# A quantised feed-forward, attention, feed-forward chain: VectorE's order in the first feed-forward, written out in place of a loop

**Profiler page.** One profiled execution on the slowest core, in us unless ns is written; L12 is line 12 of the kernel. 1 busy time (PEld: TensorE's weight loads), 2 busy tenths in 40 slices (PEclk: granted clock), 3 DMA queues, 4 the chain that ended last, 5 costly groups with the idle time before them and its releaser, 6 DMA issues.

```text
span 276.1 us, 5186 instructions
## 1 busy us (share of the span) xinstructions
PE 240.6 (87%) x1419; PEld 184.2 (67%) x1419; DVE 226.5 (82%) x609; ACT 179.1 (65%) x382; POOL 202.6 (73%) x274
## 2 busy tenths in 40 slices
PE   0592869999999999999999999979699899999995
PEld 0471537776877678978887776855368568667684
DVE  3877799999999967545879998768999898977883
ACT  2545467677867566665587877975658748747462
POOL 3666577978879997624667899536778898895682
PEclk9999599999999999999999999999799999999999
DMA  7700000000000000000000000000000110110103
GB/s 189 222 0 1 0 2 2 0 1 2 0 0 0 0 1 2 0 2 1 1 2 0 2 2 0 2 1 0 0 1 2 39 39 0 40 39 0 40 0 114
DMA packets 7422, 5.21 MB, mean 19 GB/s; under 512 B 294, under 2 KB 6630, under 8 KB 7398
## 3 DMA queue, kind: packets, MB, share of 16 engines
q1 hardware_dynamic: 6459, 4.38, 5.7%
q10 hardware_dynamic: 939, 0.56, 0.7%
HBM read 2.83 MB, written 2.10 MB: 18 GB/s over the span
## 4 chain that ended last, share of the span: by engine, by line
PE 39%; DVE 17%; POOL 17%; issue 16%; ACT 8%; DMA 1%; DVEq 0%; ACTq 0%; POOLq 0%
PE b_d L1262 8%; PE b_g L1213 5%; PE b_s L1303 4%; PE b_u L1223 3%; DVE hid L913 3%; POOL hq L502 3%; ACT xn L624 3%; POOL xq L476 2%; PE b_g L1237 2%; DVE h_ngrid L964 2%; PE b_x L1196 2%; PE b_d L1258 2%; DVE ffn_norm_stats L882 2%; PE b_g L1330 2%; PE b_u L1317 2%
## 5 line engine op out<-in xcount | busy, mean ns | idle before, releaser
L1213 PE MATMUL b_g<-wguT,xqT 128*128 128x352 f32 x128 | 46.2, 483 | 7.5 <-ACT hqT L692 4.3
L1262 PE MATMUL b_d<-wdT,hqT 128*128 128x128 f32 x372 | 50.5, 277 | 0.8 <-ACT hqT L692 0.7
L502 POOL TENSOR_TENSOR hq<-h_ngrid,h_nscale 128x352 f32<-128x352 f32 x63 | 48.2, 786 | 2.7 <-DVE h_ngrid L964 2.2
L483 POOL TENSOR_TENSOR h_v<-hid,h_inv 128x704 f32<-128x704 f32 x31 | 43.0, 1388 | 9.6 <-DVE h_inv L935 9.2
L1262 PEld LDWEIGHTS b_d<-wdT,hqT 128*128 128x128 f32 x372 | 45.8, 191 | 3.7 <-ACT hqT L692 0.8
L1223 PE MATMUL b_u<-wguT,xqT 128*128 128x352 f32 x128 | 45.2, 476 | 1.8 <-DVE hid L913 1.8
L692 ACT ACTIVATE hqT<-b_g 128x384 f32<-128x384 f32 x64 | 27.8, 487 | 13.1 <-PE b_g L1237 13.1
L1213 PEld LDWEIGHTS b_g<-wguT,xqT 128*128 128x128 f32 x128 | 22.4, 193 | 19.8 <-ACT hqT L692 7.2
L913 DVE TENSOR_TENSOR hid<-sg,b_u 128x704 f32<-128x704 f32 x32 | 27.8, 867 | 8.2 <-PE b_u L1223 6.8
L1223 PEld LDWEIGHTS b_u<-wguT,xqT 128*128 128x128 f32 x128 | 23.8, 196 | 15.5 <-DVE hid L913 4.3
L624 ACT ACTIVATE xn<-resid,ffn_norm_nmean_rstd,ffn_norm_rstd 128x128 f32<-128x128 f32 (+1 forms) x64 | 26.8, 483 | 8.1 <-POOL ffn_norm_nmean_rstd L449 8.1
(11 more groups left out here) (124 smaller groups left out, 472.5 us busy)
## 6 DMA issues: line engine op xcount, KB each, us to landing
out<-resid SPq DMA_DIRECT2D x7, 256.0 KB, 2.4
resid<-L_attn_x SPq DMA_DIRECT2D x2, 256.0 KB, 4.6
w_gate_raw<-L_ffn_w_gate ACTq DMA_DIRECT2D x1, 176.0 KB
w_up_raw<-L_ffn_w_up SPq DMA_DIRECT2D x1, 176.0 KB
w_down_raw<-L_ffn_w_down ACTq DMA_DIRECT2D x1, 176.0 KB, 5.1
out<-resid SPq DMA_DIRECT2D x1, 128.0 KB, 1.9
out<-resid SPq DMA_DIRECT2D x2, 64.0 KB, 1.6
qkv_raw<-L_attn_W_q ACTq DMA_DIRECT2D x1, 64.0 KB, 4.3
```

The lines of the kernel that those rows point to most:

```text
L483: g.tensor_tensor(h_v4[:, j, :].rearrange("p (n k) -> p n k", k=BLOCK), hid[:, j, :, :].rearrange("p t (n k) -> p (t n) k", k=BLOCK), h_in ...
L502: g.tensor_tensor(hq[:, j, t, 0:F].rearrange("p (n k) -> p n k", k=BLOCK), h_ngrid[:, j, t * F:(t + 1) * F].rearrange("p (n k) -> p n k", ...
L1213: last = t_.matmul(b_g[:, t, 0:F], xqT[:, par, c * P:(c + 1) * P], wguT[:, 0, :], start=True, stop=True)
L1262: last = t_.matmul(at, hqT[0:r, t, c * P:(c + 1) * P], wdT[0:r, c, :], start=not start and not before_last and c == 0, stop=(c == FC - 1))
```

**Old kernel.**

| | us |
|---|---|
| time, median of 3 (lowest, highest) | 278.87 (278.54, 279.18) |
| the profiled execution: its own time | 277.87 |
| the profiled execution: span of the trace | 276.1 |
| busy TensorE / VectorE / GpSimd / ScalarE | 240.6 / 226.5 / 202.6 / 179.1 |

**Reference program.**

```python
def fp4_quant_dequant(x):            # blocks of 16 along the last dim
    scale = max(max(abs(block)) / 6, 1e-12)
    ...                              # nearest of 0 .5 1 1.5 2 3 4 6, with sign, times scale
def fp4_linear(x, w):
    return einsum('bsk,nk->bsn', fp4_quant_dequant(x), fp4_quant_dequant(w))
def ffn(x):                          # 128 -> 352 -> 128
    h = silu(fp4_linear(x, w_gate)) * fp4_linear(x, w_up)
    return fp4_linear(h, w_down)
x = x + 0.5 * ffn(layernorm(x))
x = x + causal_attention(layernorm(x), W_q, W_k, W_v)
x = x + 0.5 * ffn(layernorm(x))
```

**Patch.** VectorE gets a step function of its own for the first feed-forward, with the same instructions in another order. `run_layers` writes steps 2 to 5 out for every engine, where it had a loop. What each of the other engines does, and its order, stays.

```diff
@@ run_layers
             first(1, 1)
-            loop(eng, first, 2, B - 3, 2)
+            steps(first, 2, B - 3)
@@ VectorE
+            def first_ffn_step(b, k, new_rows=True, parts=(0, 1, 2, 3)):
+                g = b
+                x1, x2 = rows_to_scale(0, b, k, new_rows), rows_to_normalise(0, b, k, new_rows)
+                if 0 in parts:
+                    if pair(2 * k - 1):
+                        hidden(2 * g - 1, 1)
+                    if x1:
+                        x_largest(x1[0], x1[1])
+                    if pair(2 * k - 1):
+                        h_largest(2 * g - 1, 1)
+                    if x1:
+                        x_down(x1[0])
+                    if pair(2 * k - 1):
+                        h_down(2 * g - 1, 1, k == 1)
+                    if x1:
+                        x_inverse(x1[0])
+                    if pair(2 * k - 1):
+                        h_inverse(2 * g - 1, 1, k == 1)
+                    if pair(2 * k - 2):
+                        h_add_magic(2 * g - 2, 0)
+                if 1 in parts:
+                    if x2:
+                        moments(ffn_norm, x2[0], x2[0], False)
+                    if pair(2 * k - 2):
+                        h_take_magic(2 * g - 2, 0, k == 1)
+                    if x2:
+                        dve.wait_ge(ffn_norm.s_stats, x2[0] + 1)
+                        mean_variance(ffn_norm)
+                    if x1:
+                        x_add_square(x1[0])
+                    if seq(k):
+                        hidden(2 * g, 0)
+                if 2 in parts:
+                    if pair(2 * k - 1):
+                        h_add_magic(2 * g - 1, 1)
+                    if seq(k):
+                        h_largest(2 * g, 0)
+                    if x1:
+                        x_take_square(x1[0])
+                    if seq(k):
+                        h_down(2 * g, 0, k == 0)
+                    if pair(2 * k - 1):
+                        h_take_magic(2 * g - 1, 1, k == 1)
+                    if seq(k):
+                        h_inverse(2 * g, 0, k == 0)
...
-            run_layers(dve, ffn(0), rows(0), att_step, ffn(B), rows(B), weights)
+            run_layers(dve, first_ffn_step, rows(0), att_step, ffn(B), rows(B), weights)
```

**Outcome.** New time over old: 0.9835, so faster.

| | before | after |
|---|---|---|
| time, median of 5 (lowest, highest), us | 278.61 (278.48, 279.18) | 273.91 (273.45, 274.70) |
| ratio, 95% interval | | 0.9835 (0.9814 to 0.9855) |
| the profiled execution: its own time / span, us | 277.87 / 276.1 | 273.89 / 272.1 |

The change takes 4.7 us off. The forecast started from 278.87 us for the kernel before, which took 278.61 here; the measured ratio times 278.87 is 274.3 us, inside the range.

What follows compares the result with a forecast made beforehand. The prediction took VectorE to bound the first feed-forward's step, with TensorE able to give at most about 0.75 us. Five steps at 0.65 us give 3.3, steps 6 and 7 0.2: 278.87 - 3.5 = 275.4 us, between 274.0 and 277.8.

Steps and rivals of the forecast that it cites:

- VectorE waits for its own moments: First feed-forward, ahead of x_sum: a 0.46 us hole from waiting for the moments, five times, closed by putting h_ngrid between.
- VectorE bounds the step: First feed-forward: VectorE bounds the 11.22 us step, working one instruction after another with a single visible hole, 0.46 us.
- Pairs taken apart, 0.05 to 0.1 us each: VectorE's step: three pairs that wait for its last result are separated, saving an estimated 0.05 to 0.1 us each.
- TensorE can give no more: First feed-forward: TensorE is busy about 10.45 us of a step, so 0.75 us is nearly all it can give.
- Five steps at 0.65: First feed-forward: five steps that still take moments, step 1 included, each save 0.65 us, giving 3.3 us.
- Steps 6 and 7: First feed-forward, after the five steps at 0.65 us: these two give another 0.2 us.
- Code fetched late: Four written-out steps on five engines: late instruction fetch stalls each 1 us, time about 279.5 us; slower had chance 0.07.

**Why the prediction had the right direction and the wrong cause.**

**The main cause.** x_sum reads a square that ScalarE writes into the buffer b_x, and VectorE came to x_sum before that square was done. The new order puts h_ngrid and the moments' mean_var first, so the square is done when VectorE arrives. That one move alone, with the steps written out (and the wait for the moments moved along, worth 0.05 us a step by itself), took the kernel from 277.8 to 274.2 us (ratio 0.9866, where the whole change has 0.9835) and a middle step from 11.22 to 10.66 us.

**"VectorE waits for its own moments": wrong.** The prediction took the releaser that the profile named for the hole of 0.46 us ahead of x_sum. With only that wait moved behind h_ngrid, x_sum still waited 0.41 us, the step was 11.16 us and the ratio 0.9991 (0.9972 to 1.0011). With VectorE left alone and ScalarE squaring ahead of its Silu the hole was gone (ratio 0.9898). The square's end, 0.08 us before x_sum in steps 2 to 5, had been in the trace all along. That the forecast of the time held is luck as far as the cause goes: the same move cures both.

**"VectorE bounds the step": wrong for the step before.** VectorE was full but for one hole because it stood in a ring: x_sum, its work up to x_ngrid, GpSimd's xq, TensorE's transpose, down and gate, ScalarE's Silu and square, and x_sum again. The chain of waits before shows one turn, from x_ngrid to x_sum, with ScalarE's part at its end put down to the moments (POOL is GpSimd, POOLq its queue; PE is TensorE):

```profile
60.95 0.61 DVE x_ngrid L951
61.56 0.03 POOLq L475
61.59 0.08 POOL hq L502
61.67 0.02 POOLq L482
61.69 1.06 POOL xq L476
...
62.80 0.66 PE b_x L1196 x4
63.45 0.22 PE b_d L1258 x2
63.68 0.67 PE b_d L1262 x6
64.35 0.22 PE b_d L1258 x2
64.57 0.67 PE b_d L1262 x6
65.24 1.20 PE b_g L1213 x4
...
67.80 0.09 DVE x_sum L945
```

From x_sum at 56.58 to x_sum at 67.80 is 11.22 us, the whole step. The ring has a second arm of almost the same length: behind mean_var GpSimd prepares the next rows' normalisation and hq with next to no pause, and only then xq; its hq ended at 61.67, 0.1 us behind x_ngrid. Both arms begin with h_ngrid and mean_var as long as x_sum stands ahead of them.

In such a ring VectorE's work counts only where it delays xq. With all other moves made and x_sum left ahead of h_ngrid, x_ngrid came 0.24 us sooner after x_sum (4.05 us in place of 4.29), xq only 0.16 us sooner (4.94 in place of 5.10), as GpSimd was still at hq. The step was 11.01 us, not the 10.86 that VectorE's own sum gives, and the hole grew to 0.59 us. Taking h_ngrid (0.80 us from start to start) and mean_var (0.29) out of both arms is why the move is worth so much. The Trainium skill ("Perfetto Trace Analysis", Optimization Strategy) says that a gap repeating on the engine that should be saturated can mean too few buffers for the next tile. Here it repeated in every middle step, and moving one instruction closed it, with no buffer added.

**"Pairs taken apart, 0.05 to 0.1 us each": the mechanism is there, its worth depends on who bounds.** Three pairs in which VectorE waits for its own last result were to be separated. Against the one move alone the whole change's steps 1 to 6 are 0.93 us shorter (64.26 against 65.19): 0.32 in step 2 (10.33 against 10.65), where VectorE shows no hole in either, only 0.08 or 0.09 in each of steps 3 to 5, where TensorE had taken over, and the rest in steps 1 and 6.

**"TensorE can give no more": right.** 0.65 us a step was forecast, and steps 3 to 5 gained 0.64. With 0.6 us of VectorE's work left out of each step they stayed at 10.58 us. It is this limit that makes the size agree: VectorE's own saving was put at 0.6 to 0.75 us and was 0.89 in step 2.

**The mis-sized term: steps 1 and 2.** "Five steps at 0.65" made them 1.3 us; they gave 1.24 + 0.89 = 2.13. In step 1 x_sum had waited 1.37 us, not 0.46: the gate ahead of the square took 2.71 us for four matmuls, where it takes 1.35 later. The granted clock was 0.50 from 28 to 33 us, the lower of its two levels (1.2 GHz), after TensorE had stood idle for 5.6 us. With the square ahead of Silu, and so not behind that gate, step 1 had no hole. In step 2 VectorE in the new order catches up with TensorE: at the step's start it takes up TensorE's product b_u 1.85 us after its end, at the next step's start 0.10 us after. Steps 6 and 7 together were forecast at 0.2 us and gave 0.38 less 0.32 given back behind step 6.

**"Code fetched late": didn't come.** The feared loss was 1 us in each of four written-out steps. Written out alone, the steps are 11.22 us as in the loop. In all seven traces with the steps written out the part behind the attention's first mask takes 158.17 to 158.26 us, where the one trace with the loop has 158.59. So the 0.35 us go with the writing out rather than with the order; they arise in the attention, whose code is the same. Their cause was not looked for, and the time of the run that only wrote the steps out (ratio 0.9974, 0.9959 to 0.9990) and of that which also moved the wait (0.9991, 0.9972 to 1.0011) leave their size open between nothing and 0.4%.

**What to carry to other kernels.**

Check the releaser that a profile infers against the ends of all inputs of the waiting instruction: one that ends a constant few hundredths of a us before every start is the likelier maker. An engine that is some 95% busy, as VectorE was here, can still stand in a ring; then follow the ring once round, with every arm of it, and move out of it whatever needn't lie in it. What the engine saves elsewhere only lengthens its wait.

**What the runs showed of the hardware.**

In the middle steps, waiting for its own last result costs VectorE little: 0.03 to 0.04 us from an end to the next start (in the kernel before, hid ends at 59.12 and h_amax starts at 59.16), where an independent instruction starts some 0.08 us before the end (after, x_sum ends at 66.54 and hid starts at 66.46). A pair taken apart is thus worth about 0.11 us; three gave 0.32 us in step 2. A loop whose waits use registers cost VectorE nothing beside written-out steps with constants: 11.22 us a step both, with the same gaps between its instructions.
